# A mixture-of-experts block behind a recurrence: other order and other operations in the first stage and in the routing behind it

### Which function is being tuned?

```python
def reference(x, ctx_2048, g_xattn, g_ffn, time_decay, time_first, Wg, bg, W1, W2):
    # x, ctx: (8, 256, 512); W1: (4, 512, 2048); W2: (4, 2048, 512)
    x = x + jnp.tanh(g_xattn[0]) * _wkv(time_decay, time_first, k=_layernorm(x), v=ctx_2048)
    x = x + jnp.tanh(g_ffn[0]) * _moe(_layernorm(x), Wg, bg, W1, W2)
    return x

# _wkv, for each sequence and channel, step by step:
#   y_t = (aa + e^(u + k_t) v_t) / (bb + e^(u + k_t));  aa, bb decay by e^(-e^time_decay) and take e^k_t v_t, e^k_t

def _moe(x, Wg, bg, W1, W2):          # N = 2048 tokens, E = 4 experts, TOPK = 2, capacity = 512
    logits = flat_x @ Wg + bg
    top_vals, top_idx = jax.lax.top_k(logits, TOPK)
    probs = softmax(logits with all but the two best at -inf)
    for i in range(E):
        score = jnp.where((top_idx == i).any(-1), probs[:, i], -jnp.inf)
        sel_p, sel_idx = jax.lax.top_k(score, capacity)
        p = jnp.where(jnp.isfinite(sel_p), sel_p, 0.0)[:, None]
        h = jax.nn.gelu(flat_x[sel_idx] @ W1[i], approximate=False)
        out = out.at[sel_idx].add(h @ W2[i] * p)
    return out
```

### Which lines change?

`scales1` of a group is issued on POOL ahead of the unit's quotient, and `shifts1` on DVE moves from the end of a unit to behind the scan of the next. Four of the eight sums of w1's magnitudes stay in the units, the other four go to the end of ACT's first stage, three of them behind the exponential of the logits; the load of w1 is issued one wait earlier. The second moments of tiles 13 to 15 are taken by DVE, those of 14 and 15 straight from PSUM. In the ranking, the passes over equal logits are replaced by three small comparisons that overwrite the entries below the diagonal, the row maximum and the exponential move ahead of the ranking, and the spread copy is made in two halves. POOL's `norm2` of tiles 10 to 15 waits until that copy is done. The scale of w1 moves from rounds 0 to 3 to rounds 3 to 7, and five small steps move from the rounds to ahead of them.

```diff
+SHIFTS1 = {0: 1, 3: 2, 6: 3, 10: 4}
...
-NORMS2 = {7: (0,), 8: (1,), 13: (2,), 14: (3,), 15: (4, 5), 17: (6,), 18: (7,), 19: (8, 9)}
-SUMS = range(8, 16)
+NORMS2 = {8: (0,), 9: (1,), 14: (2,), 15: (3,), 16: (4,), 17: (5,), 18: (6,), 19: (7,)}
+SUMS = (10, 11, 14, 15)
+EDGE2 = (0, 2, 6, 10, 13, 16)
...
-        PX, PR, PL = 4, [5, 6], 7
+        PX, PL = 4, 7
+        PR = [5, 6] * (TT // 2 - 1) + [3, 0]
...
             sp.dma_start(c_sb[:, FIRST[3] - RING:FIRST[4] - RING, :], rows_of(c_v, FIRST[3], FIRST[4])).then_inc(s_c[4], 16)
+            sp.dma_start(w1_raw[:, :, :], w1_v[:, 0]).then_inc(s_w1, 16)
             sp.wait_ge(s_m, FIRST[5] - RING)
             sp.dma_start(c_sb[:, FIRST[4] - RING:FIRST[5] - RING, :], rows_of(c_v, FIRST[4], FIRST[5])).then_inc(s_c[5], 16)
-            sp.dma_start(w1_raw[:, :, :], w1_v[:, 0]).then_inc(s_w1, 16)
...
-            top_everywhere(1, 0, PW)
-            pe.wait_ge(b_wide, 1)
             for i in range(TT // Q):
+                if i % (TT // Q // 2) == 0:
+                    pe.wait_ge(b_wide, i // (TT // Q // 2) + 1)
                 last = nc.tensor.transpose(ps[:, 0, i * P:(i + 1) * P], prob_x[:, i, :], ident)
             last.then_inc(b_lanes, 1)
             for r in range(ROUNDS):
                 pe.wait_ge(b_spot, r + 1)
                 nc.tensor.matmul(ps[:, PC, 0:LANES], group16[:, :], spot[:, :], start=True, stop=True).then_inc(b_lane_n, 1)
+                if r == 3:
+                    top_everywhere(1, 0, PW)
...
                 act.wait_ge(s_row, t + 1)
-                nc.scalar.activation(x_sb[:, t, :], ps[:, PR[t % 2], :], ACT.Copy, accum_out=sum2[:, t:t + 1]).then_inc(s_x1, 1)
+                if t >= FIRST[NG - 1]:
+                    act.wait_ge(s_bn2, t - EDGE2[NG - 1] + 1)
+                nc.scalar.activation(x_sb[:, t, :], ps[:, PR[t], :], ACT.Copy, accum_out=sum2[:, t:t + 1]).then_inc(s_x1, 1)
...
-            for t in rows_out(UNITS - 1):
-                take_rows(t)
-                sum_squares(t)
-            for t in tiles_of(NG - 1):
-                take_rows(t)
+            take_rows(TT - 3)
+            take_rows(TT - 2)
             router_copy(1)
-
+            take_rows(TT - 1)
+            w1_half_row(len(SUMS))
             act.wait_ge(b_shift, 1)
-            nc.scalar.activation(pex[:, :, :], lg[:, :, :], ACT.Exp).then_inc(b_exp, 1)
+            nc.scalar.activation(pex[:, :, :], pex[:, :, :], ACT.Exp).then_inc(b_exp, 1)
+            for j in range(len(SUMS) + 1, 2 * CT):
+                w1_half_row(j)
...
             for u in range(UNITS):
-                quotient(u)
                 if u in SCALES1:
                     scales1(SCALES1[u])
+                quotient(u)
                 if u in SCALES2:
                     scales2(SCALES2[u])
                 for t in ROWS_IN.get(u, ()):
                     m_rows(t)
                 for t in NORMS2.get(u, ()):
                     norm2(t)
+            norm2(8)
             scales2(NG - 2)
+            norm2(9)
             scales2(NG - 1)
...
-            for t in range(FIRST[NG - 2], TT):
+            pool.wait_ge(b_wide, 2)
+            for t in range(10, TT):
                 norm2(t)
...
                 scan(u)
-                if u == 0:
-                    shifts1(1)
+                if u in SHIFTS1:
+                    shifts1(SHIFTS1[u])
...
-                if u in SCALES1:
-                    shifts1(SCALES1[u])
             residual(UNITS - 1)
+            for i, t in enumerate(range(EDGE2[NG - 1], TT)):
+                if t < FIRST[NG - 1]:
+                    dve.wait_ge(s_x1, t + 1)
+                    nc.vector.bn_stats(bn2[:, i, :], x_sb[:, t, :]).then_inc(s_bn2, 1)
+                else:
+                    dve.wait_ge(s_row, t + 1)
+                    nc.vector.bn_stats(bn2[:, i, :], ps[:, PR[t], :]).then_inc(s_bn2, 1)
...
-            dve.wait_ge(c_w1sum, START + 2 * CT)
-            nc.vector.tensor_reduce(wtop[:, 0:1], wmax[:, 0, :], AX.X, ALU.max).then_inc(c_wtop, 1)
-            for i, t in enumerate(tiles_of(NG - 1)):
-                dve.wait_ge(s_x1, t + 1)
-                nc.vector.bn_stats(bn2[:, i, :], x_sb[:, t, :]).then_inc(s_bn2, 1)
...
+            step(nc.vector.tensor_reduce(lmax[:, :], lg[:, :, :], AX.X, ALU.max))
+            nc.vector.tensor_tensor(pex[:, :, :], lg[:, :, :], over_experts(lmax[:, :]), ALU.subtract).then_inc(b_shift, 1)
...
             step(nc.vector.tensor_tensor(b4, theirs, mine, ALU.is_gt))
-            step(nc.vector.tensor_tensor(t4, theirs, mine, ALU.is_equal))
-            step(nc.vector.tensor_tensor(ties[:, :, :], ties[:, :, :],
-                                         cst[:, C_TIE:C_TIE + E * E].unsqueeze(1).to_broadcast([P, TT, E * E]), ALU.mult))
-            step(nc.vector.tensor_tensor(beats[:, :, :], beats[:, :, :], ties[:, :, :], ALU.add))
-            step(nc.vector.tensor_reduce(assigned[:, :, :], b4, AX.X, ALU.add))
-            step(nc.vector.tensor_scalar(assigned[:, :, :], assigned[:, :, :], float(TOPK), None, ALU.is_lt))
-
-            step(nc.vector.tensor_reduce(lmax[:, :], lg[:, :, :], AX.X, ALU.max))
-            nc.vector.tensor_tensor(lg[:, :, :], lg[:, :, :], over_experts(lmax[:, :]), ALU.subtract).then_inc(b_shift, 1)
+            for i in range(1, E):
+                nc.vector.tensor_tensor(b4[:, :, i, 0:i], lg[:, :, 0:i], lg[:, :, i:i + 1].to_broadcast([P, TT, i]),
+                                        ALU.is_ge).then_inc(b_dve, 1)
+            steps[0] += E - 1
+            dve.wait_ge(b_dve, steps[0])
+            step(nc.vector.tensor_reduce(rank[:, :, :], b4, AX.X, ALU.add))
             dve.wait_ge(b_exp, 1)
-            step(nc.vector.tensor_tensor(pex[:, :, :], pex[:, :, :], assigned[:, :, :], ALU.mult))
+            step(nc.vector.scalar_tensor_tensor(pex[:, :, :], rank[:, :, :], float(TOPK), pex[:, :, :], ALU.is_lt, ALU.mult))
...
                 if r == 0:
+                    step(nc.vector.tensor_copy(vals[:, :, :, 2], rest[:, :, :]))
+                elif r == 1:
+                    step(nc.vector.tensor_tensor(rest[:, :, :], rest[:, :, :], vals[:, :, :, 2], ALU.subtract))
+                elif r == 2:
+                    step(nc.vector.tensor_scalar(vals[:, :, :, 3], rest[:, :, :], 2048.0, None, ALU.mult))
+                elif r == 3:
+                    dve.wait_ge(c_w1sum, START + 2 * CT)
+                    nc.vector.tensor_reduce(wtop[:, 0:1], wmax[:, 0, :], AX.X, ALU.max).then_inc(c_wtop, 1)
+                elif r == 4:
                     widest(1, 0, PW)
-                elif r == 1:
+                elif r == 5:
                     power_of(1, 0)
-                elif r == 2:
+                elif r == 6:
                     bounded_power(1, 0)
-                elif r == 3:
+                elif r == 7:
                     scales_of(1, 0)
...
+            nc.vector.tensor_copy(vals[:, :, :, 0], cst[:, C_TOK:C_TOK + TT].unsqueeze(1).to_broadcast([P, E, TT]))
+            step(nc.vector.tensor_tensor(prob[:, :, :], pex[:, :, :], over_experts(psum_r[:, :]), ALU.mult))
+            step(nc.vector.tensor_copy(vals[:, :, :, 1], prob_e))
+            step(nc.vector.tensor_tensor(rest[:, :, :], prob_e, vals[:, :, :, 1], ALU.subtract))
+            step(nc.vector.tensor_scalar(rest[:, :, :], rest[:, :, :], 2048.0, None, ALU.mult))
             dve.wait_ge(b_lanes, 1)
```

More of the change, by code:

```diff
@@ L57 @@
 RMAX = bass.bass_isa.ReduceOp.max
-C_ID, C_TRI, C_GRP, C_IOTA, C_TOK, C_TIE, C_RESET, C_ONE, C_LANE = 0, 128, 256, 384, 512, 528, 544, 672, 680
+C_ID, C_TRI, C_GRP, C_IOTA, C_TOK, C_RESET, C_ONE, C_LANE = 0, 128, 256, 384, 512, 528, 656, 664
 C_ALL = C_LANE + ROUNDS
@@ L109, in constant_table @@
     t[:, C_TOK:C_TOK + TT] = np.arange(TT)[None] * P + np.arange(P)[:, None]
-    t[:, C_TIE:C_TIE + E * E] = np.tril(np.ones((E, E)), -1).reshape(1, -1)
     t[:, C_RESET:C_RESET + 2 * E * TT] = (np.arange(2 * E * TT) % TT != 0)
@@ L193, in program @@
         beats = part(arena, at, (TT, E * E))
-        ties = part(arena, at, (TT, E * E))
         tot = part(arena, at, (2 * E * TT,))
@@ L222, in program @@
         square = sb("square", [P, D], BF16)
-        bn2 = sb("bn2", [P, SPT * GROUPS[-1], 6])
-        mv2 = sb("mv2", [P, SPT * GROUPS[-1], 2])
+        bn2 = sb("bn2", [P, TT - EDGE2[NG - 1], 6])
+        mv2 = sb("mv2", [P, TT - EDGE2[NG - 1], 2])
         mhalf = sb("mhalf", [P, TT])
         lg = sb("lg", [P, TT, E])
-        assigned = sb("assigned", [P, TT, E])
+        rank = sb("rank", [P, TT, E])
         lmax = sb("lmax", [P, TT])
@@ L477, in residual_rows @@
                 pe.wait_ge(s_x1t, CT * (g + 1))
-                if t >= 2:
+                if 2 <= t < FIRST[NG - 1]:
                     pe.wait_ge(s_x1, t - 1)
                 for k in range(CT):
-                    last = nc.tensor.transpose(ps[:, PR[t % 2], k * P:(k + 1) * P], x1t[:, g % 2, k, part_t], ident)
```

(82 more changed lines are left out.)

### What does the profiler show before the change?

The page is one execution under the profiler, slowest core; times in us unless marked ns, Lnnn a source line. Parts: engine busy times, 40 slices in busy tenths (PEclk is TensorE's granted clock), DMA queues, the critical chain, the costliest instruction groups (busy, mean ns, idle before and its releaser), DMA issues.

```text
span 515.5 us, 7235 instructions
## 1 busy us (share of the span) xinstructions
PE 423.9 (82%) x2012; PEld 203.5 (39%) x2012; DVE 321.2 (62%) x609; ACT 252.1 (49%) x377; POOL 113.2 (22%) x118
## 2 busy tenths in 40 slices
PE   0665758771017999999999999999999999999992
PEld 0442434340003444444444444444444544444440
DVE  4977979967874999328278825547951826772000
ACT  3624659992461555776155479235567715550000
POOL 1735543755003100312100040210022110000211
PEclk9998779886557999999999999999999999999997
DMA  7827311148902250663800092750038111000221
GB/s 226 333 81 279 130 41 44 40 179 306 330 0 83 81 245 0 222 208 79 293 15 1 5 370 52 236 151 0 1 131 297 20 22 20 0 0 2 27 36 20
DMA packets 24691, 59.31 MB, mean 115 GB/s; under 512 B 3040, under 2 KB 3040, under 8 KB 22624
## 3 DMA queue, kind: packets, MB, share of 16 engines
q1 hardware_dynamic: 19072, 50.69, 26.6%
q0 software_dynamic: 3584, 8.39, 8.1%
q10 hardware_dynamic: 2016, 0.02, 0.2%
HBM read 46.51 MB, written 12.58 MB: 115 GB/s over the span
## 4 chain that ended last, share of the span: by engine, by line
PE 67%; DVE 6%; issue 1%; ACT 1%; POOL 1%; DMA 1%; ACTq 0%; POOLq 0%; DVEq 0%
PE ps L613 32%; PE ps L628 32%; DVE arena L1195 1%; PE ps L576 1%; DMA arena<-xn_table,idx 1%; POOL arena L910 0%; DVE arena L1252 0%; PE ps L539 0%; DVE reached L1207 0%; ACT rows L686 0%; DVE spot L1204 0%; DVE digit L1210 0%; ACT square L693 0%; POOL result L919 0%; DVE cand L1216 0%
## 5 line engine op out<-in xcount | busy, mean ns | idle before, releaser
L613 PE MATMUL ps<-arena,early 128*128 128x512 f16 x768 | 166.4, 379 | 1.3 <-ACT arena L777 1.3
L628 PE MATMUL ps<-arena 128*128 128x512 f16 x768 | 167.4, 379 | 0.0
L613 PEld LDWEIGHTS ps<-arena,early 128*128 x768 | 75.0, 98 | 91.9 <-issue 2.1
L628 PEld LDWEIGHTS ps<-arena 128*128 128x128 f16 x768 | 74.9, 98 | 88.6
L792 ACT ACTIVATE arena<-ps,up 128x512 f32<-128x512 f32 x64 | 44.0, 687 | 84.0 <-PE ps L613 81.3
L1323 DVE TENSOR_SCALAR arena<-ps,yscale 128x512 f32<-128x512 f32 x16 | 12.0, 750 | 82.7 <-PE ps L628 61.3
L919 POOL DMA_INDIRECT result<-arena,idx x16 | 26.0, 1624 | 160.1 <-DVE arena L1323 158.5
L787 ACT ACTIVATE arena<-rows,down x64 | 45.6, 713 | 30.1 <-PE ps L628 30.1
L1308 DVE SCALAR_TENSOR_TENSOR arena<-arena,h_down 128x512 f32 x64 | 48.1, 752 | 9.7 <-DVE arena L1306 0.8
L1283 DVE SCALAR_TENSOR_TENSOR early<-w_raw,down,early 128x2048 f16<-128x2048 f32 x16 | 36.9, 2347 | 26.3 <-ACT early L753 22.3
L910 POOL DMA_INDIRECT arena<-xn_table,idx x16 | 17.1, 1071 | 160.8 <-DVE plist L1266 157.1
(11 more groups left out here) (162 smaller groups left out, 388.2 us busy)
## 6 DMA issues: line engine op xcount, KB each, us to landing
w_raw<-in_L_ffn_W SPq DMA_DIRECT2D x4, 4096.0 KB
rows<-in_L_ffn_W SPq DMA_DIRECT2D x4, 4096.0 KB, 16.4
rows<-in_x SPq DMA_DIRECT2D x3, 1024.0 KB, 9.9
result<-rows SPq DMA_DIRECT2D x3, 1024.0 KB, 5.7
early<-in_ctx SPq DMA_DIRECT2D x4, 512.0 KB, 7.3
early<-in_ctx SPq DMA_DIRECT2D x2, 1024.0 KB, 6.5
xn_table<-arena SPq DMA_DIRECT2D x4, 512.0 KB, 3.3
xn_table<-arena SPq DMA_DIRECT2D x2, 1024.0 KB, 4.3
```

The source lines that it names most:

```text
L613: last = nc.tensor.matmul(ps[:, PH[q], :], w[:, k, at], t[:, k, :], start=n == 0, stop=n == 3 * CT - 1)
L628: last = nc.tensor.matmul(ps[:, PY[s % 2], :], h[:, t, s * P:(s + 1) * P], w[:, t, :], start=t == 0 and n == 0, stop=t == HT - 1 and n == 2)
```

### What were the times without the change?

| | us |
|---|---|
| time, median of 3 runs | 517.32 |
| time of the profiled execution | 517.26 |
| its span | 515.5 |
| DVE busy in 16.40 to 113.50 (first stage) | 83.71 of 97.10 |
| ACT, POOL, PE busy there | 62.60, 52.50, 66.72 |
| DVE busy in 113.50 to 128.00 (ranking) | 9.20 of 14.50 |
| DVE busy in 128.00 to 149.00 (rounds) | 17.40 of 21.00 |
| PE busy in 162.00 to 515.50 (experts) | 342.39 of 353.50 |

### Did it help?

New time over old: 0.9746, so faster.

The changed kernel takes 504.85 us (median of four runs, 503.61 to 505.29) against 517.48 us (517.28 to 518.98) of the kernel before beside it: ratio 0.9746, 95% interval 0.972 to 0.9772. The profiled execution has a span of 503.4 us against 515.5.

The account below looks back on a forecast made before the run. Three stretches decide: the first stage, where VectorE is rarely idle, the tail to the first count, and the later stretch, released by ACT. 9 + 1.3 + 3 - 0.6 - 2 = 10.7 us less: 506.6 us, range 503.5 to 510.

Parts of the forecast that it names:

- The first stage: VectorE's idle time at three group shifts, waiting for POOL's r: 9.5 us less 0.8, about 9 us gained (8.7 to 9.5).
- The shifts beside POOL's multiply: Two first-stage shifts on VectorE, 1.22 us against 0.16 for the free one, may stay stretched; no gain counted.
- A waiting time of 0.8 us: At the earliest group's shift the moments come late, so about 0.8 us of VectorE's waiting for r remains.
- The tail: From the last residual to the logits' last scaling: the last moments skip two row copies, 1.3 us gained.
- The ranking up to the first count: From the logits' last scaling to the first count: 8.7 us becomes 5.5 to 6, so 3 us less.
- The first rounds: Rounds right after the first count: they give back 0.6 us of the gain.
- The later scale of w1: Scale moves from round 3 to 7; ACT becomes the releaser and the experts start 2 us later, counted from the first count.
- The two ways to a slower kernel: Quotients return 9 us as residual waits, POOL's held tiles stretch rounds by 4 us: 519 us; slower given 0.03.

### Why was the prediction right?

The main cause of the measured outcome is POOL's order. GpSimd computed a group's scale r behind the unit's quotient, for which it first had to wait for ScalarE (2.46 us in the second of three cases), and VectorE, which is the engine without slack in the first stage (83.71 us busy of 97.10), stood idle for r three times, 9.49 us in all. With the scales ahead of the quotient and the shift behind the next scan, 0.51 us of that is left. The scales put ahead of the quotient in the kernel before, and nothing else changed, took 507.37 us against 517.61: 10.24 us of the 12.6 that the whole change brings. With the shift moved as well it was 507.78 us.

The first stage was put at 9 us, which is 9.5 us of waiting less 0.8, or 8.7, rounded up. It measured 9.44. That this lies within its bounds of 8.7 to 9.5 is partly luck: with only the order of the first normalisation changed it was 10.41, and in two kernels with the whole changed first stage and other work behind it 10.82 and 11.02. The shifts beside POOL's multiply were expected to stay as long as before, and in those three runs the first step of the second of the three shifts took 0.14 us and not 1.2. In the profiled run of the changed kernel it took 1.24 again. Of SBUF the Trainium skill says ("SBUF — State Buffer", "Who interferes with whom") that a VectorE instruction with two SBUF inputs and a GpSimd instruction that reads SBUF exclude each other for a whole instruction, and whichever issues first goes first. In the lengths the traces agree: the step takes either 0.14 us or 1.24 us, the latter close to the 1.27 us of one POOL multiply, and at the earliest group 0.68 us, beside a multiply of 0.72. Which of the two came first the rows do not tell, as POOL's multiply starts 0.04 or 0.05 us ahead of the step in all four runs.

A waiting time of 0.8 us was expected for the shift of the earliest group; 0.51 was measured, and the step behind the wait took 0.68 us, where it had taken 0.16.

The tail, from the last residual to the logits' last scaling, was put at 1.3 us and gave 0.98. The ranking up to the first count was put at 3 us and gave 3.51 (8.66 to 5.15). Two causes were named for it, the passes over ties and the POOL tiles beside them. With the six tiles not held until the spread copy is done but let go at once, 1.18 us of it came back (time 504.80 us), so the larger part, 2.33 us, is the other edits there. The three passes over ties took 2.64 us and the three small comparisons take 0.41 in their place; how the rest divides was not run.

The first rounds were to give 0.6 us back. They do: the first two take 2.19 and 2.39 us against 1.90 and 2.03, which is 0.65 us. The same steps are then missing in the later rounds, which the sum left out, and from the first count to the start of the last step of the tenth round it takes 20.67 us against 20.60. So this term, 0.6 in the sum, measured 0.07.

The later scale of w1 was to make ScalarE the releaser and cost 2 us at the start of the experts. ScalarE is the releaser: VectorE waits 2.40 us for its last magnitudes. From the first count to the first expert product the changed kernel takes 1.86 us more (41.61 against 39.75). That is close to the 2 us, but along another way. The addends of the forecast, 7.4 us and four rounds of 2.04, make 15.6 us from the first count to the start of the halves of w1, and 15.8 was written; it measured 16.28, because the longer first rounds lie ahead of it. The sum thus took the first rounds off twice, as 0.6 us and within a delay that is counted from the first count. And TensorE's transpose of the second top (the largest sum of magnitudes of w2) comes 2.49 us later but the product only 1.86, because before the change TensorE had waited there for gathered rows, 0.36, 0.60 and 0.58 us, and after it does not. The forecast passed the delay on in full.

How much of this price is ScalarE's is open in part: with w1's scale three rounds sooner (503.18 us) the wait fell to 0.49 us, but the product came only 0.95 us sooner, because TensorE's twelve warm-up products then took 5.33 us and not 4.61. They vary as much between runs whose code there is the same.

The two ways to a slower kernel that were named did not come about. The quotients, now behind the scales, do not return the gain as waits: VectorE waits for them 2.7 us in the first stage, against 3.2 before. The six held tiles were feared to stretch the rounds by 4 us; the first two rounds, which they run beside, are the 0.65 us above.

The sum of the measured terms is 9.44 + 0.98 + 3.51 - 1.86 = 12.07 us, the 0.07 of the rounds being part of the 1.86, against 10.7 forecast; the spans differ by 12.1. The first stage gave 0.44 us and the ranking 0.51 more than was put down, the tail 0.32 less, and the rounds and the experts' start together took 0.74 less than the 2.6 put down.

### What carries over to other kernels?

Where an engine without slack waits for a short result of another engine, look first at what that other engine issues ahead of it: here two small POOL operations (1.04 and 0.23 us for four tiles) stood behind a 1.27 us multiply that itself waited 2.46 us for its input. Moved ahead of it, with nothing else changed, they took 7.66 of 9.49 us of idle time away, and moving the consumer as well gained nothing in time. Small work that is moved out of the way of one chain arrives at the head of another; count its followers to the place where they meet the main chain, as for the 2.40 us wait for w2's magnitudes. And what a removed wait pays back is read at the end of its chain: 1.91 us less waiting ahead of TensorE's warm-up gave 0.95 us, in one execution each.

### What did the runs show of the hardware that had not been expected?

Executions of the same changed kernel differ by up to 1.7 us (503.61 to 505.29). The traces show a likely source: a shift of four numbers a partition costs 1.3 us in three profiled runs (0.14 and 1.12) and 2.4 us in another (1.24 and 1.19), though POOL's multiply starts 0.04 or 0.05 us ahead of it in all four.

Twelve warm-up products of the same shape took 4.61 us in the changed kernel, with a mean granted clock of 0.80 from the second top to the first product, and 5.33 us with 0.73 in the run with w1's scale sooner, in which PE had resumed 3.2 us sooner. That PE's earlier start is the reason is not shown: over the six profiled kernels the twelve took 4.26 to 5.33 us, and two with the same code and the same idle time of PE there, the kernel before and the one with only the order changed, took 4.50 and 5.33. In all of 114.00 to 135.00 of the changed kernel, in which PE was busy for 2.32 us, the granted clock was 0.50, which is 1.2 GHz of its 2.4; in 150.00 to 300.00, with PE busy for 148.73 us, it was 1.00. The page "TensorE: Matmul & The Clock Gate" of the Trainium skill, section "Part 1: The HAM clock gate (the "warmup" mystery)", has TensorE's clock gated between these two levels by how busy it is; these two stretches agree.
